# Routing weights in two fp32r halves instead of three bf16 thirds, and a new issue order, in an eight-layer graph and mixture network

### Which function is being tuned?

```python
def _layernorm(x, axis=-1, eps=1e-05):
    m = jnp.mean(x, axis=axis, keepdims=True)
    v = jnp.var(x, axis=axis, keepdims=True)
    return (x - m) / jnp.sqrt(v + eps)
...
    def _L0_ffn_ref(x, Wg, bg, W1, b1, W2, b2):
        gate_scores = jnp.einsum('bsd,ed->bse', x, Wg) + bg
        topk_scores, topk_idx = jax.lax.top_k(gate_scores, K)
        topk_probs = jax.nn.softmax(topk_scores, axis=-1)
        combine = jnp.sum(topk_probs[..., None] * jax.nn.one_hot(topk_idx, E, dtype=x.dtype), axis=-2)
        out = jnp.zeros_like(x)
        for e in range(E):
            h = jax.nn.relu(jnp.einsum('bsd,hd->bsh', x, W1[e]) + b1[e])
            y = jnp.einsum('bsh,dh->bsd', h, W2[e]) + b2[e]
            out = out + combine[..., e:e + 1] * y
        return out
...
    x = x + _L0_gnn_ref(_layernorm(x, axis=-1), adj, L0_gnn_W, L0_gnn_b_lin, L0_gnn_b)
    x = x + _L0_ffn_ref(_layernorm(x, axis=-1), L0_ffn_Wg, L0_ffn_bg, L0_ffn_W1, L0_ffn_b1, L0_ffn_W2, L0_ffn_b2)
...
    x = x + _L3_gnn_ref(_layernorm(x, axis=-1), L3_gnn_W, adj, L3_gnn_bias)
    x = x + _L3_ffn_ref(_layernorm(x, axis=-1), L3_ffn_gate_w, L3_ffn_gate_b, L3_ffn_W1, L3_ffn_b1, L3_ffn_W2, L3_ffn_b2)
    return x
```

### Which lines change?

The sum of both gates is written twice, as fp32, into the 128 columns per graph of a work tile (expert e in columns e and 64 + e). Four fp32 transposes per routing turn it. ScalarE copies all 128 rows as fp32r, the high half of each weight, and VectorE overwrites rows 64 to 127 with what is left, the low half. The selector becomes fp32r with a one in both halves, so a spread product sums high and low. The three bf16 thirds, their five VectorE steps and the memsets go. The output biases are split into two fp32r tiles instead of three bf16 ones, which makes two bias products per mixture. The gate products are written to the spread's bank instead of the second up bank, and the first up product no longer waits for the logits to be read. The tiles of weights share memory with a work tile, and the yields and delays of the scheduler are other numbers, so that the order of all stages changes.

```diff
--- before.py
+++ after.py
@@ -75,6 +75,7 @@
     N_COLUMNS += _width
+HALF = P // 2
 B2_ROWS = {0: ("b2_first", 0, 3 * MOST), 1: ("b2_first", 64, 64 + 3 * MOST),
@@ -137,9 +138,8 @@
-        self.selector = self.sb("selector", [P, MOST], BF16)
-        self.ident_bf = self.sb("ident_bf", [P, P], BF16)
-        self.own_weights = [self.sb(f"own_weights{g}", [P, COLS], BF16) for g in range(GROUPS)]
+        self.selector = self.sb("selector", [P, MOST], F32R)
+        self.own_weights = [side.own_weights for side in self.sides]
@@ -174,9 +174,14 @@
                 self.low.append(self.sb(f"hid_low{n}", [P, COLS], F32R))
+            elif n == 5:
+                self.work.append(self.sb(f"work{n}", [P, COLS]))
             else:
-                self.work.append(self.sb(f"work{n}", [P, COLS]))
+                with chip.nc.sbuf_tensor(f"{tag}work{n}", [P, COLS], F32) as shared:
+                    self.work.append(shared)
+                self.own_weights = self.sb("own_weights", [P, COLS], F32R)
         self.xn = self.work[6]
+        self.weights_twice = self.work[5]
@@ -198,7 +203,6 @@
         self.hot = self.sb("hot", [P, GB, 2, MOST])
-        self.thirds = self.sb("thirds", [P, GB, 96], BF16)
         self.edge_score = self.sb("edge_score", [P, ET, ROWS])
@@ -258,15 +262,10 @@
         chip = self.chip
-        for side in chip.sides:
-            pool.memset(side.thirds[:, :, :], 0.0).then_inc(self.set, 1)
         pool.memset(self.ones[:, :], 1.0).then_inc(self.set, 1)
-        for weights in chip.own_weights:
-            pool.memset(weights[:, :], 0.0).then_inc(self.set, 1)
         pool.wait_ge(self.constants_loaded, 16)
         pool.tensor_copy(chip.ident_r[:, :], chip.const("ident")).then_inc(self.identities, 1)
-        pool.tensor_copy(chip.ident_bf[:, :], chip.const("ident")).then_inc(self.identities, 1)
-        pool.tensor_copy(chip.selector[:, :], chip.const("selector")).then_inc(self.identities, 1)
+        pool.tensor_scalar(chip.selector[:, :], chip.const("selector"), 0.0, None, ALU.mult).then_inc(self.identities, 1)
         pool.tensor_copy(chip.lstm_selector[:, :], chip.const("selector"))\
@@ -275,7 +274,7 @@
     ticks = 4
-    COSTS = ("P.4", "V1.2", "P.1", "V.1")
+    COSTS = ("P.4", "V1.6", "P.1", "V.1")
@@ -299,13 +298,13 @@
             pe.wait_ge(chip.setup.constants_loaded, 16)
-            pe.wait_ge(chip.setup.set, 3)
+            pe.wait_ge(chip.setup.set, 1)
             self.sums.wait_free(pe)
...
             pe.wait_ge(self.ready, 7)
-            pe.wait_ge(chip.setup.identities, 4)
+            pe.wait_ge(chip.setup.identities, 3)
             self.rows_turned.wait_free(pe)
@@ -328,6 +327,10 @@
                 .then_inc(self.ready, 1)
+            dve.wait_ge(chip.setup.identities, 2)
+            for first in (0, HALF):
+                picks = slice(first, first + MOST)
+                dve.tensor_copy(chip.selector[picks, :], chip.const("selector")[picks, :]).then_inc(self.ready, 1)
             self.sums.wait_filled(dve)
@@ -340,29 +343,38 @@
-    ticks = 5
-    COSTS = ("V.2", "V.2", "V.2", "V.2", "V.2")
+    ticks = 3
+    COSTS = ("G.5", "V.3", "V.2")
...
         self.before = count_of(chip, "b2_steps", 5)
-        chip.b2[layer.n] = [chip.sb(f"b2_{layer.n}_{i}", [3 * MOST, P], BF16) for i in range(3)]
         name, first, last = B2_ROWS[layer.n]
+        self.raw = chip.constants[first:first + MOST, AT[name]]
+        self.same = slice(first, first + MOST)
+        self.high, self.low = (chip.sb(f"b2_{layer.n}_{half}", [P, P], F32R) for half in ("high", "low"))
         layer.biases = self
-        self.left = chip.constants[first:last, AT[name]]
         layer.b2_ready = self.before + 5
...
+    def pool(self, pool, t):
+        if t == 0:
+            pool.wait_ge(self.chip.setup.constants_loaded, 16)
+            if self.before:
+                pool.wait_ge(self.step, self.before)
+            for rows in (self.high, self.low):
+                pool.tensor_scalar(rows[:, :], self.chip.const("ident"), 0.0, None, ALU.mult).then_inc(self.step, 1)
+
     def dve(self, dve, t):
-        parts = self.chip.b2[self.layer.n]
-        if t == 0:
+        if t == 1:
             dve.wait_ge(self.chip.layer_one.others_loaded, 16)
-        else:
-            dve.wait_ge(self.step, self.before + t)
-        if t % 2 == 0:
-            dve.tensor_copy(parts[t // 2][:, :], self.left).then_inc(self.step, 1)
-        else:
-            dve.tensor_tensor(self.left, self.left, parts[t // 2][:, :], ALU.subtract).then_inc(self.step, 1)
+            dve.wait_ge(self.step, self.before + 2)
+            for first in (0, HALF):
+                dve.tensor_copy(self.high[first:first + MOST, :], self.raw).then_inc(self.step, 1)
+        if t == 2:
+            dve.wait_ge(self.step, self.before + 4)
+            dve.tensor_tensor(self.low[0:MOST, :], self.raw, self.high[self.same, :].bitcast(F32), ALU.subtract)\
+                .then_inc(self.step, 1)
@@ -633,13 +645,14 @@
     TOKENS, EXPONENTIALS = 2, 6
-    COSTS = ("P.4", "A1.1", "V.6 P.9", "V.1", "V.3", "V.2", "A.3 V1.1", "V1.1", "V.8", "P.2", "A.6")
+    COSTS = ("P.4", "A1.1", "V.6 P.9", "V.1", "V.3", "V.2", "A.3 V1.1", "V1.1", "P.5", "A.6", "V.7")
...
         b0, b1, b2 = side.banks
-        self.turned, self.gated, self.turned_weights = b0.fill(), b1.fill(), b2.fill()
+        self.turned, self.gated, self.turned_weights = b0.fill(), b2.fill(), b2.fill()
         self.high_ready = side.sem("tokens_high_ready")
+        self.weights_high = side.sem("weights_high_ready")
         self.top_step, self.exp_ready = side.sem("top_step"), side.sem("exp_ready")
@@ -648,7 +661,7 @@
         self.A_END = 1 + self.full
-        self.STEPS = self.A_END + 5 + 4 * (layer.weighting == "renormed") + 7 + (E < MOST)
+        self.STEPS = self.A_END + 5 + 4 * (layer.weighting == "renormed") + 2
         self.before = count_of(side, "route_steps", self.STEPS)
@@ -670,13 +683,11 @@
             mm.then_inc(self.gated.filled, 1)
-        if t == 9:
+        if t == 8:
             pe.wait_ge(self.step, self.before + self.STEPS)
-            pe.wait_ge(chip.setup.identities, 2)
             self.turned_weights.wait_free(pe)
             for b in range(GB):
-                mm = pe.transpose(tile_of(self.turned_weights.psum[0:96, :].bitcast(BF16), b),
-                                  self.side.thirds[:, b, :], chip.ident_bf[:, :])
+                mm = pe.transpose(tile_of(self.turned_weights.psum, b), tile_of(self.side.weights_twice, b), chip.const("ident"))
             mm.then_inc(self.turned_weights.filled, 1)
@@ -690,11 +701,10 @@
             act.activation(self.side.pair[:, :, :], self.side.shifted[:, :, :], ACT.Exp).then_inc(self.exp_ready, 1)
-        if t == 10:
+        if t == 9:
             self.turned_weights.wait_filled(act)
-            act.wait_ge(chip.setup.set, 5)
-            act.activation(chip.own_weights[g][0:3 * MOST, :], self.turned_weights.psum[0:3 * MOST, :].bitcast(BF16)[:, 0:COLS],
-                           ACT.Copy).then_inc(self.turned_weights.taken, 1)
+            act.activation(chip.own_weights[g][:, :], self.turned_weights.psum[:, :], ACT.Copy)\
+                .then_inc(self.weights_high, 1)
@@ -714,8 +724,14 @@
             op.then_inc(self.top_step, 1)
-        if t >= 5:
+        if 5 <= t <= 7:
             self.weigh(dve, t)
+        if t == 10:
+
+            dve.wait_ge(self.weights_high, self.n + 1)
+            weights = chip.own_weights[g][HALF:P, :]
+            dve.tensor_tensor(weights, self.turned_weights.psum[HALF:P, :], weights.bitcast(F32), ALU.subtract)\
+                .then_inc(self.turned_weights.taken, 1)
@@ -733,7 +749,6 @@
-        left = hot[:, :, 0, :]
         if t == 5:
@@ -751,10 +766,6 @@
                                    self.side.top_atf[:, :, :].unsqueeze(3).to_broadcast([P, GB, 2, E]), ALU.is_equal))
-            dve.wait_ge(chip.setup.set, 2)
-            if E < MOST:
-                rest = self.side.thirds[:, :, 0:3 * MOST].rearrange("p b (n e) -> p b n e", n=3)[:, :, :, E:MOST]
-                then(dve.memset(rest, 0.0))
         if t == 7:
@@ -774,15 +785,10 @@
             wait_steps()
-            then(dve.tensor_tensor(left, left, hot[:, :, 1, :], ALU.add))
-        if t == 8:
-            for i in range(3):
-                third = self.side.thirds[:, :, i * MOST:i * MOST + E]
-                wait_steps()
-                then(dve.tensor_copy(third, left))
-                if i < 2:
-                    wait_steps()
-                    then(dve.tensor_tensor(left, left, third, ALU.subtract))
+
+            twice = self.side.weights_twice[:, :].rearrange("p (b n e) -> p b n e", b=GB, n=2)[:, :, :, 0:E]
+            first, second = (hot[:, :, i, :].unsqueeze(2).to_broadcast([P, GB, 2, E]) for i in range(2))
+            then(dve.tensor_tensor(twice, first, second, ALU.add))
@@ -874,7 +880,6 @@
             mix.routing.wait_tokens(pe)
```

(20 more changed lines are left out.)

### Where does the old version spend its time?

How to read it: one execution, slowest core, us unless ns; L and a number is a source line. 1 busy time by engine, 2 the same in 40 slices (tenths; PEclk the granted TensorE clock), 3 DMA queues, 4 the chain that set the end, 5 groups by cost and what they waited for, 6 DMA issues and landing times.

```text
span 531.0 us, 8769 instructions; the slowest of 8 cores (526.0 to 531.0 us)
## 1 busy us (share of the span) xinstructions
PE 447.7 (84%) x2049; PEld 338.7 (64%) x2049; DVE 357.7 (67%) x925; ACT 352.9 (66%) x692; POOL 185.5 (35%) x183
## 2 busy tenths in 40 slices
PE   2657999567899998859898889999749999879897
PEld 2445777355778876447787556778535877647575
DVE  2687967753688787673645777666667686576683
ACT  2455898545778787657426679776527687757884
POOL 3253654310044342343201052532514444342352
PEclk9967999866999999998559999999959999989999
DMA  8940000000000002700000040000000000000001
GB/s 219 330 158 2 1 2 2 0 0 1 1 1 1 1 2 87 231 0 2 0 1 1 4 156 1 1 2 1 0 1 2 1 1 3 0 0 1 2 0 40
DMA packets 2785, 16.72 MB, mean 31 GB/s; under 512 B 305, under 2 KB 305, under 8 KB 1074
## 3 DMA queue, kind: packets, MB, share of 16 engines
q1 hardware_dynamic: 2738, 16.18, 9.5%
HBM read 15.65 MB, written 0.52 MB: 30 GB/s over the span
## 4 chain that ended last, share of the span: by engine, by line
PE 65%; DVE 12%; issue 10%; ACT 8%; POOL 3%; DMA 1%; DVEq 1%; ACTq 0%; POOLq 0%; SPq 0%
PE group_psum L883 7%; PE group_psum L1032 6%; PE group_psum L885 6%; PE group_psum L1034 6%; PE group_psum L884 6%; PE group_psum L1033 6%; PE group_psum L912 3%; PE group_psum L1269 3%; DVE group_work L956 2%; PE group_psum L519 2%; PE group_psum L1289 2%; POOL group_rstd L498 2%; PE group_psum L1262 1%; ACT group_work L488 1%; ACT group_work L938 1%
## 5 line engine op out<-in xcount | busy, mean ns | idle before, releaser
L989 POOL TENSOR_TENSOR group_hid_low<-group_work,group_hid_high 128x512 fp32r<-128x512 f32 x88 | 117.8, 1340 | 173.2 <-ACT group_hid_high L972 171.6
L938 ACT ACTIVATE group_work<-group_psum,constants 128x512 f32<-128x512 f32 x176 | 118.9, 687 | 42.4 <-PE group_psum L1034 27.3
L956 DVE TENSOR_TENSOR group_work<-group_work,group_psum 128x512 f32<-128x512 f32 x176 | 116.1, 683 | 43.1 <-PE group_psum L912 25.6
L972 ACT ACTIVATE group_hid_high<-group_work 128x512 fp32r<-128x512 f32 x176 | 107.5, 628 | 22.8 <-DVE group_work L956 22.1
L989 DVE TENSOR_TENSOR group_hid_low<-group_work,group_hid_high 128x512 fp32r<-128x512 f32 x88 | 67.6, 770 | 21.4 <-ACT group_hid_high L972 21.3
L883 PE MATMUL group_psum<-tokens_high,big_high 128*128 128x512 f32 x128 | 59.8, 467 | 5.6 <-DVE group_logits L709 3.3
L1032 PE MATMUL group_psum<-group_hid_high,big_high 128*128 128x512 f32 x128 | 55.5, 434 | 1.6 <-DVE group_hid_low L989 1.3
L885 PE MATMUL group_psum<-tokens_high,big_low 128*128 128x512 f32 x128 | 52.9, 414 | 0.0
L884 PE MATMUL group_psum<-tokens_low,big_high 128*128 128x512 f32 x128 | 52.9, 413 | 0.0
L1033 PE MATMUL group_psum<-group_hid_low,big_high 128*128 128x512 f32 x128 | 50.4, 394 | 0.0
L1034 PE MATMUL group_psum<-group_hid_high,big_low 128*128 128x512 f32 x128 | 50.4, 394 | 0.0
(11 more groups left out here) (279 smaller groups left out, 912.4 us busy)
## 6 DMA issues: line engine op xcount, KB each, us to landing
big_raw<-in_experts SPq DMA_DIRECT2D x8, 1024.0 KB, 13.7
mid_raw<-in_lstm SPq DMA_DIRECT2D x2, 1024.0 KB, 23.2
mid_raw<-in_experts SPq DMA_DIRECT2D x2, 1024.0 KB, 7.9
small_raw<-in_experts SPq DMA_DIRECT2D x1, 1024.0 KB, 26.4
constants<-in_constants SPq DMA_DIRECT2D x1, 972.5 KB, 8.6
x_all<-in_x SPq DMA_DIRECT2D x2, 256.0 KB, 11.5
out<-x_all SPq DMA_DIRECT2D x2, 256.0 KB, 2.2
constants<-in_constants SPq DMA_DIRECT2D x1, 487.5 KB, 5.8
```

What stands on the lines that cost most here:

```text
L938: act.activation(mix.hidden(k), mix.side.up[k % mix.UPS][:, :], mix.layer.act, bias=self.chip.const(f"b1_{mix.layer.n}")[:, k:k + 1]).then ...
L956: dve.tensor_tensor(mix.hidden(k), mix.hidden(k), mix.side.spread[:, :], ALU.mult).then_inc(mix.scaled_ready, 1)
L972: act.activation(mix.halves(k)[0], mix.hidden(k), ACT.Copy).then_inc(mix.high_ready, 1)
L989: return engine.tensor_tensor(low, mix.hidden(k), high.bitcast(F32), ALU.subtract)
```

### What were the times without the change?

| | |
|---|---|
| time, median of 3 runs | 532.96 us (532.26, 532.96, 544.63) |
| the profiled execution's own time | 532.74 us |
| span of its slowest core, in the trace | 531.0 us (cores 526.0 to 531.0) |
| mean granted TensorE clock of that core | 0.916 |
| busy: TensorE, its weight loads, VectorE, ScalarE, GpSimd | 447.7, 338.7, 357.7, 352.9, 185.5 us |
| chain that ended last | TensorE 65%, VectorE 12%, issue 10%, ScalarE 8%, GpSimd 3% |

### What happened to the run time?

The kernel now needs 0.57% less time.

| | before | after |
|---|---|---|
| median of 5 runs | 533.07 us | 529.24 us (528.85 to 530.08) |
| ratio to before, 95% interval | | 0.9943, 0.9930 to 0.9957 |
| span of the profiled core | 531.0 us | 527.1 us |
| busy: TensorE, weight loads, VectorE, ScalarE, GpSimd | 447.7, 338.7, 357.7, 352.9, 185.5 us | 447.8, 352.9, 352.9, 354.6, 188.0 us |
| mean granted clock of that core | 0.916 | 0.915 |

The kernel is faster by 0.6%, 529.24 us where 529 was forecast. On the two profiled cores TensorE is as busy as before, at the same clock. In some executions the cores of one die show a lower granted clock and the time is longer (one of the kernel before took 563.5 us, with four cores at 0.78 to 0.81); the ratios leave these out, while the medians of all runs are given as recorded.

The account below looks back on a forecast made before the run. TensorE was taken to bound the kernel, 447.7 of 531.0 us busy, held by the chain around routings. Chain -2.4 and bank -1.6 us, bias products and transposes cancelling, gave -4 us: 529 us, range 521 to 538.

Parts of the forecast that it names:

- the largest term of the sum: The routing chain made shorter: -0.6 us per routing, -2.4 us over eight routings, half of them hidden behind the other group's products.
- the order could move as much as the rest: The new order of issue in the whole kernel: it can move as much either way, so it got no sign.
- Shorter routing chain: Each routing, sum to weights: -1.7 for five steps, +0.7 subtraction with hand-over, +0.4 fp32 transposes; -0.6 us, -2.4 in all.
- The new weights as a gain in themselves: New weights in the old order: shorter chain, freed bank and one bias product less carry the gain; 529 to 530 us.
- The bank of the gate products: First up products no longer wait for the logits: 3.3 us of TensorE's idle time, of which 1.6 us counted.
- Bias products against longer transposes: TensorE: one bias product less per mixture saves 2.2 us, longer transposes return 3.2 us, mostly where it idles; these cancel.
- The spread products keep their rate in the wider type: Spread products on TensorE: assumed to run at the same rate in the wider type, so no time added.
- The way to end slower, a second starved stretch: Both groups' chains meet, TensorE starves and its clock falls, as from 200 to 300 us: 12 us more, 545 us.

### Why was the prediction right in its total, and not in its reasons?

The forecast was 529 us (521 to 538) and the time 529.24, 0.9943 of before. That the total came out was luck: the largest term of the sum brought next to nothing, and what carried the gain had been left without a sign.

**Main cause of the gain: the retuned issue order, which brings products of the last mixture forward and has a last layer to match.** On all eight cores the time from the end of layer 2 to the last addition fell from 61.1 us to 56.9 (median), while the end of layer 2 stayed about where it was, 464.3 and 465.1 us. TensorE is idle in this last stretch as long as before (6.8 and 6.7 us), but has 226 products left instead of 240, and runs at a granted clock of 1.00 on seven of the eight cores instead of 0.97. On the profiled cores the work was done between 360 and 420 us, where it issued 250 products instead of 237. There group 0, the first of a core's two groups of graphs, ended layer 2 at 388.2 us instead of 400.6 and so reached the last layer earlier. The order is needed as a whole: with identical instructions and only the last layer's yields put back, the kernel took 534.5 us, 1.0042 of before, as TensorE was then idle 12.6 us from the end of layer 2 on instead of 9.7; with all yields and delays put back it took 542.0 us. The prediction said that the order could move as much as the rest, either way, and gave it no sign. It moved more. Not shown is how the gain divides among the single yields and delays.

**Shorter routing chain, forecast at -0.6 us per routing and -2.4 us in all: missed.** From the start of the gates' sum to the finished weights the eight routings took 32.1 us before and 31.7 after, 0.05 us less per routing. The stretch from the sum to the transposes became 1.3 us shorter per routing on average, where 1.7 had been forecast. From the transposes to ScalarE's copy it became 0.3 longer, where 0.4 had been put in; the four fp32 transposes took 0.60 to 0.63 us at the high clock against 0.38 to 0.40, and 1.09 us in the one routing at the low clock. The low half added 1.0 us from the start of the copy on, where 0.7 had been put in: 0.69 us of work, 0.1 of hand-over, and 0.7 and 0.9 us more in the two routings where VectorE did not start it at once. The step treated the chain as a sum of durations, while its ends also depend on places in the queues of the engines. In one order, with the new weights at the old places, VectorE stood still 11.5 us in all ahead of the new step, waiting for ScalarE's copy. The Trainium skill says in its page "PSUM — Partial Sum Buffer", section "Engine vs sequencer instructions", that the queues of ScalarE, VectorE and GpSimd are strictly first in, first out; this trace agrees: in layer 0 the cast that stands behind that step ran at 50.28 us, though the product that it reads had been issued at 44.69.

**The new weights as a gain in themselves: wrong.** With the new weights alone, every tick at its old place, the kernel took 538.5 us (1.010). Issuing VectorE's new step later in that order gave about two fifths of it back (535.3 us, 1.006), so its blocked queue is part of the loss; the rest is not explained, and moving VectorE's steps of the bias splits later as well, off a wait of 4.0 us for GpSimd, made it worse (538.2 us). The old weights in the new order took 543.8 us (1.015); with one third instead of three it was 532.5 and 533.1 us, so it is the steps of the other two thirds that this order has no room for. TensorE's wait for the thirds, 5.9 us with three and 1.0 with one, is about half of the difference. Each half fits only the other: by the two ratios apart one would expect 1.026 together, and it is 0.994.

**The bank of the gate products, forecast at -1.6 us: borne out in the changed kernel, with a wide margin.** With it put back the changed kernel took 531.0 us, 0.9969 against 0.9943, which is 1.4 us, though the two intervals touch. The bank moved alone in the kernel before gave 0.9962 (0.9913 to 1.0010), which is undecided. The wait for the logits, 3.3 us before for the weights of layers 0 and 2, was gone; less than half of it was worth time.

**Bias products against longer transposes, forecast to cancel: right.** Eight products fewer, 0.23 us from start to start, are 1.8 us where 2.2 had been counted, and eight times 0.22 us for the longer transposes are 1.8 where 3.2 had been. TensorE was busy 447.7 us before and 447.8 after on the profiled cores.

**The spread products keep their rate in the wider type: right.** Their weight loads went from 96 to 188 ns at the median, and the products still start 0.23 us apart at full clock (514.06 and 514.29 us). The page "TensorE: Matmul & The Clock Gate" of the Trainium skill, section "Step-by-step: what each phase is for", says that the next tile's weights load while the present product runs; the trace agrees, weight loads being 14 us busier with no more time on TensorE.

**The way to end slower, a second starved stretch: real, but not in this order.** It is what the new instructions did in the order of the old yields (542.0 us). From 360 to 420 us both groups' chains met, and TensorE issued 204 products at a mean clock of 0.72, where the changed kernel has 250 at 0.91: some 10 us. The forecast had no means to tell which of the two it would be, and its range was wide enough for neither 542 nor 544. Its price of 12 us came near, but the working behind it does not hold: 0.88 was called halfway from the stretch at 0.83 to full speed and full load. Halfway in the clock alone is 0.915, which gives 8.5 us; halfway in clock times busy share (0.83 x 0.84) is 0.85, which gives 15.

Open: how the gain divides among the yields; why the granted clock of the last stretch is 0.94 with the old weights in the new order and 1.00 with the new ones, at 228 and 226 products and the same idle time (this is why it takes 60.4 us in one and 56.9 in the other); and why moving the bias steps cost 2.9 us.

### What carries over to other kernels?

When every engine issues from one precomputed order, a change of a few steps and the order are one change: each of the two alone cost 1.0 and 1.5%, and together they gained 0.6%. Putting back two pairs of numbers for the last layer alone cost 5.3 us, while taking out five steps per routing shortened the eight chains by 0.4 us in sum. So estimate the order too: ask where both groups are in their chains at once, and how much work is left when the last chain starts. When a stretch becomes shorter, count its products before calling it better run: here it had the same idle time and 14 products fewer. A step moved to another engine also blocks whatever stands behind it in that queue, so look at what the engine did in the time that the step will wait.

### What did the runs show that I had not expected?

- Four VectorE steps of 0.19 us per routing, 6 us of busy time in 533, moved one kernel by 9 to 12 us.
- A shorter wait came with a slower kernel: VectorE's wait for GpSimd fell from 4.0 to 1.9 us and the time rose from 535.3 to 538.2.
- In the kernel before, the last stretch hardly depends on the core: 61.1 to 61.2 us on eight cores whose whole spans differ by 5 us (526.0 to 531.0).
